# A macaron block (MoE, attention, MoE) on one core: the order of the query/key and value projections and of the first scores

## The edit

Units 0, 1 and 2 of each batch run with no values between them; the values follow from unit 3 on, two after each unit. Values 10 to 15 come behind the last unit: 10 and 11 ahead of the first scores, 12 and 13 behind the first, 14 and 15 behind the second. Before, values 12 and 13 stood ahead of the first scores and 14 and 15 behind them. In batch 1 the transposes, logits and picks of the routing move by one unit, and the rank matmuls stay behind values 12 and 13, which themselves are now behind the first scores.

```diff
-        VALUES = ((0,), (1,), (2,), (3,), (4, 5), (6, 7), (8, 9), (10, 11))
+        VALUES = ((), (), (), (0, 1), (2, 3), (4, 5), (6, 7), (8, 9))
 # tensor_program, batch 0
+            values(10)
+            values(11)
+            pe.wait_ge(s_qklo, UPB)
+            scores(0, [0])
             values(12)
             values(13)
-            pe.wait_ge(s_qklo, UPB)
-            scores(0, [0])
+            scores(0, [1])
             values(14)
             values(15)
-            scores(0, [1])
 # tensor_program, batch 1
-                if u == 4:
+                if u == 5:
                     for g in range(2):
                         forward(2, g)
-                if u == 5:
+                if u == 6:
                     logits(2)
+            values(VPB + 10)
+            values(VPB + 11)
+            pe.wait_ge(s_qklo, 2 * UPB)
+            scores(1, [HPB])
             values(VPB + 12)
             values(VPB + 13)
             rank(2)
-            pe.wait_ge(s_qklo, 2 * UPB)
-            scores(1, [HPB])
+            scores(1, [HPB + 1])
             values(VPB + 14)
             values(VPB + 15)
-            scores(1, [HPB + 1])
 # scalar_program
             project(0, range(UPB))
+            values(10)
...
-            project(1, range(5))
+            project(1, range(6))
             forward(2, 0)
             forward(2, 1)
-            project(1, range(5, UPB))
+            project(1, range(6, UPB))
+            values(VPB + 10)
 # vector_program
             project(0, range(UPB))
-            values(13)
+            values(11)
             wait_scattered(dve, STAGE)
             maxima(0)
+            values(13)
+            maxima(1)
             values(15)
-            loop(0, 1)
+            loop(0, 2)
...
-            project(1, range(6))
+            project(1, range(7))
             route_pick(2)
-            project(1, (6, 7))
+            project(1, (7,))
+            values(VPB + 11)
+            maxima(HPB)
             values(VPB + 13)
             rank_copy(2)
-            maxima(HPB)
+            maxima(HPB + 1)
             values(VPB + 15)
-            maxima(HPB + 1)
             maxima(HPB + 2)
             loop(1, 3)
```

## The program it belongs to

```python
x = x + 0.5 * ffn(layernorm(x))          # routed to 2 of 8 experts, gelu between w1 and w2
q, k, v = (einsum of layernorm(x) with the query, key and value projections)
sim  = einsum('bnkh,bmhk->bnhm', q, k)
attn = softmax(sim / sqrt(16), axis=1)   # over the queries n
x = x + einsum('bnhv,dhv->bnd', einsum('bnhm,bmhv->bnhv', attn, v), output_proj)
x = x + 0.5 * ffn(layernorm(x))
```

## Where the time went without the edit

| | |
|---|---|
| median of three runs | 671.6 us (670.13 to 672.28) |
| profiled execution: its own time / its span | 671.36 us / 669.6 us |
| mean granted clock of TensorE | 0.981 |
| PE busy | 607.4 us (91%) |
| VectorE busy | 500.2 us (75%) |
| ScalarE busy | 474.6 us (71%) |
| GpSimd busy | 245.3 us (37%) |
| chain that ended last: PE / VectorE / DMA / issue | 82% / 6% / 4% / 4% |
| projections up to the first products, batch 0 | 143.3 to 167.5 us |
| projections up to the first products, batch 1 | 345.9 to 374.1 us |

### Profiler output for the unedited kernel

One profiled execution on the slowest core, in us unless ns is written; L12 is line 12 of the kernel. 1 busy time (PEld: TensorE's weight loads), 2 busy tenths in 40 slices (PEclk: granted clock), 3 DMA queues, 4 the chain that ended last, 5 costly groups with the idle time before them and its releaser, 6 DMA issues.

```text
span 669.6 us, 12064 instructions
## 1 busy us (share of the span) xinstructions
PE 607.4 (91%) x3668; PEld 366.2 (55%) x3668; DVE 500.2 (75%) x1187; ACT 474.6 (71%) x804; POOL 245.3 (37%) x370
## 2 busy tenths in 40 slices
PE   3539999998999999999999899999999997999990
PEld 2539999985233332333497223333333386999990
DVE  6523646767899999999746899999999923754563
ACT  3306766655899999999523789999999923666661
POOL 4477645640165311111240015531111111477761
PEclk9999999999899999999999899999999998999996
DMA  7835403038971111010018512112110060013423
GB/s 227 334 99 177 124 27 87 31 109 282 185 125 63 64 64 47 18 64 0 1 45 282 209 64 87 55 49 65 63 64 1 24 194 2 31 50 106 126 69 95
DMA packets 53073, 63.68 MB, mean 95 GB/s; under 512 B 6749, under 2 KB 37862, under 8 KB 52756
## 3 DMA queue, kind: packets, MB, share of 16 engines
q1 hardware_dynamic: 48020, 54.47, 27.5%
q0 software_dynamic: 4992, 8.45, 3.9%
HBM read 38.94 MB, written 25.77 MB: 97 GB/s over the span
## 4 chain that ended last, share of the span: by engine, by line
PE 82%; DVE 6%; DMA 4%; issue 4%; POOL 2%; ACT 1%; SPq 1%; ACTq 0%; DVEq 0%; POOLq 0%
PE ps L617 35%; PE ps L605 12%; PE ps L529 11%; PE ps L516 11%; PE ps L636 4%; PE ps L473 2%; DVE ef L1133 1%; PE ps L499 1%; DMA yl<-picked 1%; DMA ks<-qk_parts 1%; POOL slots L1284 1%; PE ps L481 1%; PE ps L590 1%; DMA picked<-ysb,xs 1%; POOL picked L1292 1%
## 5 line engine op out<-in xcount | busy, mean ns | idle before, releaser
L1133 DVE TENSOR_SCALAR_CACHE_REDUCE ef<-ps 128x1024 f32<-128x1024 f32 x256 | 306.9, 1214 | 11.5 <-PE ps L605 5.9
L824 ACT ACTIVATE ef<-ef,nmax 128x1024 f32<-128x1024 f32 x256 | 293.9, 1148 | 14.8 <-DVE ef L1133 8.6
L617 PE MATMUL ps<-ef,vs 128*64 128x512 f32 x1024 | 251.2, 612 | 0.2
L1317 POOL TENSOR_TENSOR vs<-V,rsum 128x128 f32<-128x128 f32 x128 | 51.1, 400 | 274.8 <-DVE rsum L1139 274.8
L617 PEld LDWEIGHTS ps<-ef,vs 128*64 128x64 f32 x1024 | 63.6, 137 | 122.8 <-issue 109.3
L1292 POOL DMA_INDIRECT picked<-ysb,xs x92 | 90.3, 982 | 65.1 <-DVE ysb L1079 49.9
L1066 DVE TENSOR_TENSOR pre<-ps,bias 128x512 f32<-128x512 f32 x92 | 63.3, 689 | 58.0 <-PE ps L516 50.0
L605 PE MATMUL ps<-qs,ks 64*128 64x512 f32 x512 | 99.5, 449 | 6.3 <-DVE ef L1133 4.6
L775 ACT ACTIVATE gel<-pre 128x512 f32<-128x512 f32 x92 | 57.8, 628 | 63.8 <-DVE pre L1066 62.8
L516 PE MATMUL ps<-xT,wt 128*128 128x128 f32 x736 | 100.4, 281 | 2.2 <-ACT wt L767 1.8
L605 PEld LDWEIGHTS ps<-qs,ks 64*128 64x128 f32 x512 | 40.4, 186 | 111.7 <-DVE ef L1133 104.9
(11 more groups left out here) (112 smaller groups left out, 395.3 us busy)
## 6 DMA issues: line engine op xcount, KB each, us to landing
e<-in_w SPq DMA_DIRECT2D x4, 2048.0 KB, 8.5
qs<-qk_parts SPq DMA_DIRECT2D x32, 256.0 KB
ks<-qk_parts SPq DMA_DIRECT2D x32, 256.0 KB
xs<-slots SPq DMA_DIRECT2D x20, 258.0 KB, 4.8
yl<-picked SPq DMA_DIRECT2D x16, 256.0 KB, 3.9
qk_parts<-sthi SPq DMA_DIRECT2D x16, 256.0 KB, 3.6
qk_parts<-stlo SPq DMA_DIRECT2D x16, 256.0 KB, 4.2
slots<-blanks SPq DMA_DIRECT2D x2, 1483.5 KB, 11.1
```

The source lines that it names most:

```text
L617: last = nc.tensor.matmul(bank(6 + half)[x * VD:(x + 1) * VD, :], vs[:, t % VRING, x * VD:(x + 1) * VD], ef[:, (2 * t + x) % ERING, half * ...
L824: nc.scalar.activation(ef[:, c, :], ef[:, c, :], ACT.Exp, scale=-1.0, bias=nmax[:, c:c + 1], accum_out=esum[:, c:c + 1]).then_inc(s_exp, 1)
L1133: nc.vector.tensor_scalar(ef[:, c, :], bank(slot_bank(u), 2), -1.0, None, ALU.mult, ALU.min, accum_out=nmax[:, c:c + 1]).then_inc(s_max, 1)
```

## On the chip

Run time went up by 0.55%.

The changed kernel takes 675.13 us (median of 17 runs, 672.21 to 679.41) where the kernel before takes 671.6 us (17 runs, 669.19 to 673.77). The ratio is 1.0055, with a 95% interval of 1.0039 to 1.0070: about 3.7 us slower. Its runs spread over 7.2 us, those of before over 4.6.

A forecast was written before the change was run, and what follows sets the result against it. First scores were bound by a DMA round trip in batch 0 and by VectorE in batch 1, first products by VectorE. Batch 0 stays as before, batch 1 loses 0.3 us on 671.6; predicted 671.8 us, range 669.4 to 673.8.

The forecast's parts named there:

- The prediction's own sum: Whole kernel: batch 0 unchanged and 0.3 us lost in batch 1, so +0.3 us on 671.6.
- leave about 1.6 us of it, so the first scores start near 158.1: Batch 0: fourth low part ready about 2 us earlier; after SyncE's issues, first scores start near 158.1 instead of 159.8.
- 0.8 was reckoned: Batch 0, stores ahead of the first scores: SyncE's issues take some 0.8 us a unit.
- The sum for batch 0: First scores to products: 1.65 - 0.69 - 0.9 leaves 0.05 us; third maximum at 163.9 as before, products with it.
- The clock ... I leave that as it is: Half clock (0.50) after the thin stretch ahead of the products: taken as unchanged; could shorten and give back one or two microseconds.
- Batch 1: the direction was right, and 0.3 us: Batch 1: later logits' end brings the third maximum to about 371.4, where it began at 371.06; 0.3 us lost.
- not by 0.7: Batch 1: one unit more ahead of the logits (three matmuls, 0.7 us) moves their end from 358.66 to about 359.3.
- The rival named in the prediction, a longer half clock of 3 us in each batch at 674.9 us,: Wider gap ahead of third scores prolongs half clock 3 us per batch, costing 1.5 each; slower by over 0.3%: 0.20.

## Looking back

### Why the prediction was wrong

The forecast was no change: 671.8 us, 669.4 to 673.8. The change made the kernel 0.55% slower, 675.1 for 671.6 us. (The prediction's own sum, 0.3 us on 671.6, is 671.9.)

The main cause: the first scores come no earlier, while four value blocks instead of two now stand between the first and the third scores. At full clock this puts the first products of batch 0 9.4 us behind the first scores instead of 7.4 to 7.7, and a kernel with the old mixing of units and values, in which only the last values were moved behind the first scores, already took 0.44% more (0.17 to 0.71%). Batch 1 loses as well, 0.5 to 0.9 us up to its first products in an execution in which fillers in TensorE's waits kept the clock full: there the scores come earlier (19.1 us after the first queries for 21.0), but the way from them to the products grows from 7.2 to 10.1 us, and the routing comes later. Fitted over all runs by their mean granted clock, 2.8 us (standard error 0.3) are lost at an equal clock; runs that have the same clock, 0.980 and 0.981, show 673.8 for 670.9 us. The rest, 0.8 us, goes with a lower clock: 0.9776 for 0.9794 in the mean, at 4.7 us for 0.01. That difference in clock is twice its standard error of 0.0009.

**The step that failed first: "leave about 1.6 us of it, so the first scores start near 158.1".** The prediction took the fourth unit's earlier low part as an earlier landing of the first pair. Counted from the first queries, the first scores came after 16.23 us and not 14.9; before it was 16.51, and 15.99 to 16.30 in three other executions of the old mixing, so that the gain is nothing. SyncE's timeline shows why (start us, us, operation), first before, then after:

```profile
145.60 0.33 SPq L375 DMA_DIRECT2D qk_parts<-sthi  x1
...
150.07 0.45 SPq L375 DMA_DIRECT2D qk_parts<-stlo  x1
152.58 1.15 SPq L385 DMA_DIRECT2D qs<-qk_parts  x2
```

```profile
144.38 0.33 SPq L375 DMA_DIRECT2D qk_parts<-sthi  x1
...
148.25 0.65 SPq L375 DMA_DIRECT2D qk_parts<-stlo  x1
151.38 1.15 SPq L385 DMA_DIRECT2D qs<-qk_parts  x2
```

From the first store's issue to the last landing it takes 6.84 us before (145.60 to 152.44) and 6.87 after (144.38 to 151.25). The low part itself was ready 2.1 us earlier, as reckoned. But drawn together, the issues take up to 0.65 us instead of 0.46, 1.3 us for each of the last two units where 0.8 was reckoned, so the last store was issued only 0.6 us earlier; and it lands in 3.00 us instead of 2.37, which takes the rest. Both kernels have the DMA engines full in this stretch (stretch, length, busy of PE, PEld, DVE, ACT, POOL, PEclk, DMA share, GB/s; first before, then after):

```profile
147.00:151.00 4.00, 4.00 (x19) 3.31 (x18) 3.19 (x5) 2.99 (x5) 0.00 (x0) 1.00 1.01 381
```

```profile
147.00:151.00 4.00, 4.00 (x19) 3.31 (x18) 2.61 (x5) 2.37 (x4) 0.00 (x0) 1.00 0.94 358
```

In the changed kernel the stores end at 151.25, and from 146 to 150 us the share is 0.99 to 1.02 in each microsecond, at 379 to 385 GB/s. The gain was reckoned from the producer, while the transfer of eight stores of 256 KB sets the pace. With half of the stored bytes the new order did bring the first scores 1.69 us earlier than the old one with the same stores. The Trainium skill, "DMA: Bandwidth & Descriptors", section "Rules for kernel authors", says that DMAs issued from several engines all run on the same 16 DMA engines. All these stores are issued by SyncE, so no run here shows that; the trace shows the 16 engines full.

**The sum for batch 0, 1.65 (the earlier first scores) - 0.69 (a second value copy of VectorE) - 0.9 (its gap ahead of the third maximum), had the right terms and one quite wrong size.** The way from the first scores to the products grew by 1.7 us against the kernel before, where 1.6 was reckoned, and by 2.0 us against an execution of the old order whose clock fell as late (7.37 us). Without the gain of 1.65 us, the first products come at least 1.3 us later, as both kernels show that had the last four value blocks behind the first scores and a full clock up to there (25.5 and 25.6 us after the first queries, for 24.2 in the kernel before and 23.4 to 24.0 in three others with the last values as before). With half the stores the sum held, within 0.21 us.

**"The clock ... I leave that as it is" failed.** With TensorE ready 1.4 us earlier and the pair no earlier, its wait grew from 1.26 to 2.36 us, and in the profiled execution the clock was 0.50 from 160.0 to 173.7 us instead of 165.9 to 172.8. The values and scores ahead of the products then ran at 0.43 us for a value matmul that takes 0.23. With matmuls whose results nobody uses put into the two waits, the clock stayed at 1.00 until 166.9, the first products came 3.1 us earlier, and the mean fell from 675.4 to 673.6 us, with the mean clock up from 0.9776 to 0.9805; the same in the kernel before gained nothing. The early fall is a risk and not a rule: with the old mixing of units and values, the last four value blocks behind the first scores and the same wait (2.34 us) the clock held until 168.0. The Trainium skill, "TensorE: Matmul & The Clock Gate", section "Part 1: The HAM clock gate (the "warmup" mystery)", says that the window of the activity monitor runs freely and does not start anew with the kernel, so that the point of the change varies between runs. The runs show that it varies, though not the reason: the changed kernel's mean clock lies between 0.971 and 0.981, with 679 us at the one end and 672 to 673 at the other.

**Batch 1: the direction was right, and 0.3 us was too small.** The logits' end moved by 1.06 us (13.82 for 12.76 after the first queries) and not by 0.7. The additional unit costs three matmuls, 0.7 us; besides, ScalarE waits 1.84 and 0.83 us until the stores free the first of the four staging buffers, a wait that the old mixing does not have, and TensorE is held up by it for 0.28 us. With the units first, the routing later and the last values in their old place, the first products of batch 1 came 1.5 us later (29.73 for 28.24; other executions of the old order had 28.7). With the whole change and its waits filled they came after 29.16 us, 0.5 to 0.9 us later and not 0.3. The change in batch 1 alone cost 1.5 us at equal clock, and 3.5 us in the mean with its lower clock (0.9752).

**The rival named in the prediction, a longer half clock of 3 us in each batch at 674.9 us,** had a share of the right mechanism, and that its time was nearly hit is luck: the clock fell ahead of the last values and scores, and the larger part of the loss is the order's.

Open: the split between clock and order rests on the mean clock of whole runs, not on a profile of each, and that mean holds stretches which the change does not touch; the two parts of the change, each alone, lost 1.7 us (units first and routing later) and 3.3 us (values late) at equal clock and only 2.8 together, of which the profiles explain a part; in batch 1 the later routing and the close units were not tried apart; why the changed kernel with half the stores had a lower clock (0.9744) than with all of them (0.9776) was not found; and the two batches' changes alone each lost about as much as both together, which only the clock of each set of runs (0.9735 and 0.9752 for 0.9776) accounts for.

### What to carry to other kernels

Before an earlier producer is counted as an earlier arrival, measure from the first issue to the last landing, and see whether the DMA engines are full meanwhile: if they are, the transfers set the pace, and the work taken away from in front of the wait turns into idle time of the engine. Work moved behind the first item of a loop is not free if the third item's buffer waits for all of it; count to the first instruction that feeds the bound engine. And compare kernels at equal granted clock where a reorder moves idle time of TensorE.

### What the runs showed of the hardware

Half clock can stay through dense work: with the change in batch 0 alone TensorE was busy for 7.97 of the 8 us from 160 to 168, at 0.50 all the time, and the clock rose only at 176.8. It need not: in batch 1 of the changed kernel it began among value blocks as dense (368.2) and ended after 3.4 us. Where it began near the first products it lasted 3.4 or 6.9 us. Eight stores of 256 KB from SBUF to DRAM kept the 16 DMA engines full at some 380 GB/s, whether issued over 4.9 or 4.5 us. Runs of the changed kernel differ among themselves by 0.010 of mean clock and 7 us, more than the change itself.
